# Another order of the same pieces on five engines, in the second phase of a hybrid attention and expert block

## The chip, the cores and the metric

The kernel runs on one core of a Trainium2 chip. Its time is the device time of one launch in microseconds; the median of three runs is quoted. A profile belongs to one further execution, with a time of its own.

## What is computed

The input x has 8 sequences of 512 tokens with 128 features, in fp32. Four layers are added to it one after the other, each behind a layernorm:

```python
x = x + _L0_attn_a_ref(_layernorm(x), ...)   # delta rule, 16 heads of 8
x = x + _L0_ffn_ref(_layernorm(x), ...)      # 8 experts, top 2, 128 -> 256 -> 128
x = x + _L0_attn_b_ref(_layernorm(x), ...)   # causal linear attention
x = x + _L0_ffn_ref(_layernorm(x), ...)      # the same experts
```

The linear attention maps queries and keys with phi = elu + 1, and carries a state S over chunks of tokens:

```python
A = jnp.einsum('bhid,bhjd->bhij', q, k) * mask
num = jnp.einsum('bhij,bhjd->bhid', A, v) + jnp.einsum('bhid,bhde->bhie', q, S)
den = jnp.sum(A, axis=-1) + jnp.einsum('bhid,bhd->bhi', q, z) + EPS
out = num / den[..., None]
```

The expert layer takes softmax(xt @ Wg), keeps the two largest weights of each token, scales them to sum 1, and adds relu(xt @ W1[e]) @ W2[e] of those two experts by these weights.

## The kernel before

The tokens are worked through in 8 chunks c of 64 tokens, which makes 512 rows of 128 features with the 8 sequences, in four row tiles of 128. An expert layer of one chunk is called a route r: r = 0 to 7 for the first expert layer, r = 8 + c for the second. A first phase, in loops, does the delta rule with routes 0 to 5; the change doesn't touch it. The second phase, from some 407 us on, does the rest. There each engine has a list of calls written out by hand (SP from L655, POOL from L988, ACT from L1459, PE from L2171, DVE from L3138). An engine works its list strictly from top to bottom, and the engines meet through semaphores alone. So a call that waits holds everything that stands below it in its engine's list.

Routes 0 to 5 and 15 are dense: all eight experts are computed for all rows (dense_up L2150 with the matmuls of L1824 to L1826, dense_down L2155, relu L1184 on ACT, dense_mix L2744 on DVE). Routes 6 to 14 are sparse, in groups (6), (7, 8), (9, 10), (11, 12) and (13, 14). For one of them:

- DVE ranks the logits (moe_rank, select), PE counts the rows of each expert by matmuls (place, L2082), DVE makes row numbers (rows, L3050), tables (table, L3076) and gates.
- POOL's scatter(r) (L961, eight indirect DMAs) writes each row to its expert's room in DRAM, s_xs. SP's pads(g) (L605) fills up the rooms with zeros.
- 56 pairs of tiles p follow, numbered through all groups; a group starts at p = 0, 8, 20, 32 and 44. SP's tile_load(p) fetches rows (L632) and weights (L635). PE turns them (tile_turn, L2109), ACT copies (tile_copy, L1349), PE multiplies by W1 (tile_up, L2118), ACT takes the relu (tile_relu, L1356), PE multiplies by W2 (tile_down, L2139), ACT copies the result to ys (tile_take, L1363), and SP writes it to s_ys (tile_store, L643).
- POOL's gather(r) (L976, eight indirect DMAs) fetches the rows back, DVE's combine(r) (L3134) adds them with their gates, and SP writes them out (store_sparse, L653).

Four waits of these pieces matter for the order. tile_take(p) waits until store(p - 4) has landed, since there are four ys buffers. tile_turn(p) waits for relu(p - 2), tile_down(p) for relu(p). gather(r) waits until every tile of its group is stored, and until the combine that read the same buffer two routes earlier is done:

```python
for b in range(len(ys)):
    pool.wait_ge(tile_stored[b], 16 * len([p for p in range(last + 1) if p % len(ys) == b]))
...
if k >= 2:
    pool.wait_ge(combined, 2 * (k - 1))
```

The linear attention of chunk c stands between the tiles: lin_turn, lin_project (L1874), lin_heads(c, half) on ACT (eight activations of L1316, which part the heads), lin_v (L1326), lin_ktok, lin_scores (L2011), lin_numer (L2042), lin_out and lin_state, lin_transpose, lin_project_out (L2079), then DVE's residual and norm, lin_rstdf on ACT (L1148), and moe_transpose, moe_xfT and moe_route (L1812) of route 8 + c. PE's warm(k) (L2148) are a few matmuls whose result nobody reads.

Of the kernel before, what the change touches and what calls it, by code (L numbers as in the profile page):

```python
# [82 lines left out]
def build(nc, d, out):  # L83
    with ExitStack() as ctx:
# [324 lines left out]
        def _(sp):  # L409
# [251 lines left out]
            tile_load(4)  # L661
            tile_load(5)
            load_mid(2)
            tile_load(6)
            tile_store(1)
            tile_store(3)
            tile_store(0)
            tile_store(2)
            tile_load(7)
            tile_store(4)  # L670
            pads(1)
            tile_load(8)
            tile_load(9)
            load_mid(3)
            tile_load(10)
            tile_load(11)
            tile_store(5)
            tile_store(6)
# [5 lines left out]
            tile_store(7)  # L684
            tile_store(9)
            load_mid(4)
            tile_load(16)
            tile_load(17)
            tile_load(18)
            tile_store(10)  # L690
            tile_store(11)
            tile_load(19)
            tile_store(13)
            pads(2)
            tile_store(14)
            tile_load(20)
            tile_store(12)
            tile_load(21)
            tile_store(15)
            load_mid(5)  # L700
            tile_load(22)
            tile_store(18)
            tile_store(17)
            store_sparse(6)
            tile_store(16)
            tile_store(19)
            tile_load(23)
            tile_load(24)
            tile_load(25)
            tile_store(20)  # L710
            tile_load(26)
            tile_load(27)
            tile_store(21)
            tile_load(28)
            tile_load(29)
            tile_load(30)
            store_sparse(7)
            tile_load(31)
            tile_store(22)
            load_mid(6)  # L720
            tile_store(25)
            tile_store(23)
            tile_store(24)
            pads(3)
            tile_store(27)
# [4 lines left out]
            load_mid(7)  # L730
            tile_load(35)
            tile_load(36)
            tile_store(28)
            tile_load(37)
            tile_load(38)
            tile_store(31)
            tile_store(32)
            tile_store(29)
            tile_load(39)
            tile_store(30)  # L740
            tile_load(40)
            tile_store(33)
# [12 lines left out]
            tile_store(39)  # L755
            tile_load(44)
            tile_load(45)
            tile_load(46)
            tile_load(47)
            tile_load(48)  # L760
            tile_store(42)
            tile_store(43)
            tile_load(49)
            tile_load(50)
            tile_store(45)
            tile_load(51)
            tile_store(44)
            tile_store(47)
            tile_load(52)
            tile_store(48)  # L770
            tile_store(46)
            tile_load(53)
            tile_load(54)
            tile_store(49)
            tile_load(55)
            store_sparse(9)
            tile_store(50)
            store_sparse(10)
            store_sparse(11)
            tile_store(51)  # L780
            store_sparse(12)
            tile_store(52)
            tile_store(53)
            tile_store(54)
            tile_store(55)
# [10 lines left out]
        def _(pool):  # L796
# [201 lines left out]
            gather(9)  # L998
            scatter(14)
            lin_keep(7)  # L1000
            gather(10)
            gather(11)
            gather(12)
# [4 lines left out]
        def _(act):  # L1008
# [456 lines left out]
            lin_heads(0, 1)  # L1465
            out_square(7)
            lin_ktok(0, 1)
            out_norm(7)
            lin_rstd(1)
            last_xf(7)  # L1470
            lin_xT(1)
            moe_xfT(7)
            tile_copy(0)
            tile_relu(0)
            moe_exp(7)
            tile_copy(1)
            tile_copy(2)
            lin_exp(1)
            tile_take(0)
            lin_outT(0)  # L1480
            tile_relu(1)
            lin_heads(1, 0)
            lin_rstdf(8)
            tile_copy(3)
            tile_relu(2)
            lin_v(1)
            tile_take(1)
            moe_xfT(8)
            tile_relu(3)
            lin_ktok(1, 0)  # L1490
            tile_copy(4)
            tile_take(2)
            lin_ktok(1, 1)
            lin_rstd(2)
            lin_heads(1, 1)
            moe_exp(8)
            tile_take(3)
            tile_relu(4)
            tile_copy(5)
            tile_copy(6)  # L1500
            lin_xT(2)
            tile_relu(5)
# [7 lines left out]
            lin_rstdf(9)  # L1510
            tile_take(6)
            tile_relu(7)
            lin_v(2)
            tile_take(7)
            moe_xfT(9)
            tile_copy(8)
            lin_heads(2, 1)
            lin_ktok(2, 0)
            tile_copy(9)
            moe_exp(9)  # L1520
            lin_ktok(2, 1)
            tile_relu(8)
            tile_relu(9)
            tile_take(8)
            tile_copy(10)
            lin_rstd(3)
            lin_xT(3)
            tile_relu(10)
            tile_copy(11)
            lin_exp(3)  # L1530
            tile_take(9)
            lin_outT(2)
            lin_heads(3, 0)
            tile_relu(11)
            tile_take(10)
            tile_copy(12)
            lin_rstdf(10)
            tile_copy(13)
            moe_xfT(10)
            lin_v(3)  # L1540
            tile_relu(12)
            lin_rstd(4)
            tile_take(11)
# [1838 lines left out]
```

## Time and profile before

| | |
|---|---|
| median of 3 runs | 747.1 us (744.14, 747.1, 747.98) |
| profiled execution | 748.12 us |
| span of its profile | 746.4 us, granted clock of PE 0.934 in the mean |
| busy: PE, DVE, ACT, POOL | 616.0, 596.5, 480.5, 470.4 us |
| HBM read, written | 45.47 MB, 27.53 MB |

The span is the stretch in which the engines work; the execution's time has what lies around it too. A busy share is a mean over the whole span, so the stages are looked at one by one below. A row of a timeline gives the start in us from the span's beginning, the duration, the engine and the line, the operation, and in brackets how long the engine stood idle just before and what ended that. SPq is SP's queue of DMA issues. PE's clock is given as a share of its full speed.

### The profile page before, as it was taken

How to read it: one execution, taken by the hardware profiler on the slowest of the kernel's cores; microseconds unless marked ns; L12 is line 12 of the kernel's file. 1: busy time of each engine (PE TensorE's matmuls, PEld its weight loads, DVE VectorE, ACT ScalarE, POOL GpSimd, SP SyncE). 2: the span in 40 equal slices, each digit the busy share in tenths (PEclk: the TensorE clock that was granted, in tenths of full speed). 3: DMA queues.
4: the chain of work that ended last, by engine and by line, in shares of the span. 5: the costliest groups of instructions: out<-in, count | busy, mean ns of one | idle time of the engine just before them, and what ended most of it. 6: DMA issues, size and time to landing. Idle time of an engine off the chain costs nothing.

```text
span 746.4 us, 17594 instructions
## 1 busy us (share of the span) xinstructions
PE 616.0 (83%) x5488; PEld 497.1 (67%) x5488; DVE 596.5 (80%) x1698; ACT 480.5 (64%) x1270; POOL 470.4 (63%) x494
## 2 busy tenths in 40 slices
PE   4827375897988979878677989989999999879897
PEld 3515153786876868757566668769877888767776
DVE  4499989899999999998977869879888797554335
ACT  3985658798898987956366658547574655463442
POOL 2028999699898998999738604435427614753434
PEclk9957676999999999999989999999999999998999
DMA  6241311303213122130010333446555645655632
GB/s 231 74 101 31 86 45 46 100 22 83 72 33 112 25 65 68 32 99 15 29 43 2 124 107 119 116 146 170 148 158 163 179 129 152 191 147 153 173 102 78
DMA packets 106767, 74.01 MB, mean 99 GB/s; under 512 B 44992, under 2 KB 94656, under 8 KB 106432
## 3 DMA queue, kind: packets, MB, share of 16 engines
q1 hardware_dynamic: 102080, 63.58, 29.6%
q0 software_dynamic: 4608, 9.45, 4.4%
q8 instruction: 41, 0.67, 0.4%
q14 instruction: 38, 0.31, 0.1%
HBM read 45.47 MB, written 27.53 MB: 98 GB/s over the span
## 4 chain that ended last, share of the span: by engine, by line
PE 27%; DVE 6%; SPq 5%; ACT 4%; issue 3%; DMA 3%; POOL 2%; DVEq 0%; ACTq 0%; POOLq 0%
PE bank L2139 5%; PE bank L2118 4%; PE bank L2042 3%; PE bank L2011 3%; PE bank L2167 2%; PE bank L1874 2%; PE bank L2109 1%; SPq L632 1%; SPq L635 1%; PE bank L1846 1%; ACT wv L1356 1%; POOL s_xs L961 1%; ACT prod_mem L1316 1%; PE bank L2048 1%; DMA hid<-in_w 1%
## 5 line engine op out<-in xcount | busy, mean ns | idle before, releaser
L1846 PE MATMUL bank<-w,hid 128*128 128x128 f32 x768 | 101.1, 288 | 24.6 <-DVE y_even L2730 13.1
L1846 PEld LDWEIGHTS bank<-w,hid 128*128 128x128 f32 x768 | 96.0, 202 | 34.7 <-ACT hid L1184 10.8
L893 POOL TENSOR_TENSOR oq_mem<-hist_mem,q_t 128x384 f32<-128x384 f32 (+1 forms) x96 | 101.5, 1099 | 0.0
L1184 ACT ACTIVATE hid<-bank 128x512 f32<-128x512 f32 x112 | 62.5, 595 | 35.4 <-PE bank L1826 34.7
L2139 PE MATMUL bank<-w,wv 128*128 x448 | 64.1, 287 | 12.0 <-ACT wv L1356 10.9
L2139 PEld LDWEIGHTS bank<-w,wv 128*128 128x128 f32 x448 | 56.1, 196 | 19.2 <-issue 18.8
L976 POOL DMA_INDIRECT qkv<-s_ys,back_at x32 | 30.4, 950 | 57.6 <-DMA s_ys<-q_t 43.3
L2598 DVE TENSOR_REDUCE hist_mem<-hist_mem 128x64 f32<-128x320 f32 x128 | 62.2, 486 | 3.4
L1754 PE MATMUL bank<-xnT_h,wtap_h 128*128 128x512 f32 x104 | 49.6, 477 | 14.8 <-DVE qkv L2552 5.9
L2588 DVE TENSOR_REDUCE u<-prod_mem 128x32 f32<-128x288 f32 x128 | 57.6, 450 | 3.4
L1824 PE MATMUL bank<-xT_h,w_h 128*128 128x512 f32 x112 | 50.9, 454 | 11.2 <-ACT hid L1184 11.0
L2992 DVE TENSOR_TENSOR hist_mem<-bank,causal 128x1024 f32<-128x1024 f32 x32 | 39.0, 1219 | 22.3 <-PE bank L2011 12.0
L2580 DVE TENSOR_TENSOR prod_mem<-hist_mem,bank 128x256 f32<-128x256 f32 x128 | 53.7, 419 | 3.9 <-ACT bank L1087 0.5
L2594 DVE TENSOR_TENSOR hist_mem<-u,bank 128x256 f32<-128x256 f32 x128 | 53.7, 419 | 3.5
L1316 ACT ACTIVATE prod_mem<-prod_mem,head_mask 128x256 f32<-128x256 f32 x128 | 52.8, 500 | 2.6 <-DVE prod_mem L2981 2.6
L961 POOL DMA_INDIRECT s_xs<-squares,row_at x32 | 30.8, 962 | 36.3 <-DVE row_at L3059 27.3
L961 POOL DMA_INDIRECT s_xs<-xf,row_at x40 | 38.7, 967 | 22.3 <-DVE row_at L3059 11.4
L1356 ACT ACTIVATE wv<-bank 128x512 f32<-128x512 f32 x56 | 33.5, 599 | 27.9 <-PE bank L2118 26.5
L976 POOL DMA_INDIRECT sig<-s_ys,back_at x40 | 39.0, 976 | 12.8 <-issue 11.0
L1754 PE MATMUL bank<-xnT_l,wtap_h 128*128 128x512 f32 x104 | 45.6, 438 | 0.0
L1754 PE MATMUL bank<-xnT_h,wtap_l 128*128 128x512 f32 x104 | 45.5, 438 | 0.0
L1826 PE MATMUL bank<-xT_h,w_l 128*128 128x512 f32 x112 | 45.2, 403 | 0.0
(302 smaller groups left out, 1755.2 us busy)
## 6 DMA issues: line engine op xcount, KB each, us to landing
hid<-in_w SPq DMA_DIRECT2D x72, 128.0 KB
s_qkv<-qkv SPq DMA_DIRECT2D x24, 256.0 KB, 2.6
pin<-s_xs SPq DMA_DIRECT2D x76, 64.0 KB
pin<-s_qkv SPq DMA_DIRECT2D x16, 256.0 KB, 2.8
kk<-in_w SPq DMA_DIRECT2D x30, 128.0 KB
s_ys<-q_p SPq DMA_DIRECT2D x28, 128.0 KB
s_ys<-q_t SPq DMA_DIRECT2D x28, 128.0 KB
s_xs<-zeros SPq DMA_DIRECT2D x40, 64.0 KB
```

Of the source, the lines that this page charges most:

```text
L893: tt(oq[:, :, j, :, 0:HD], s_at, bc(turned[:, n, j], 2, HD), ALU.mult).then_inc(o_part, 1)
L961: nc.gpsimd.indirect_dma_start(s_xs[g], bass.IndirectOffsetOnAxis(ap=row_at[:, k, s, j:j + 1], axis=0), xf_at[r % 2][:, j], None).then_inc ...
L976: nc.gpsimd.indirect_dma_start(gathered_at[k % 2][:, s, j], None, s_ys[g], bass.IndirectOffsetOnAxis(ap=back_at[:, k, s, j:j + 1], axis=0) ...
L1184: nc.scalar.activation(hid[:, e % 2, f], bank[:, ZB + f, :], ACT.Relu).then_inc(hid_ready, 1)
L1316: last = nc.scalar.activation(q_bd[:, h, part], phi_q[:, part], ACT.Copy, scale=head_mask[:, h:h + 1])
L1754: last = nc.tensor.matmul(out_bank, wt[:, k], x[:, :, times], start=(p == 0), stop=(p == len(passes) - 1))
L1846: last = nc.tensor.matmul(bank[:, y_bank(e, wide), tokens], hid[:, e % 2, f, tokens], w2[:, e, f], start=(f == 0), stop=(f == FC - 1))
L2139: last = nc.tensor.matmul(bank[:, XB, D * h:D * (h + 1)], hid_tile[p % 2][:, at:at + TILE], w2[:, bass.ds(experts[p][h], 1), f].rearrange( ...
L2580: tt(prod[:, n, :, :, 0:HD].rearrange("p a m d j -> p a m (d j)"), state_now.to_broadcast([128, BS // 2, HD * HD, 2]), bc(nw[2 * n // NB][ ...
L2588: red(u[:, n].rearrange("p m (a j) -> p a m j", j=2), prod[:, n].rearrange("p a m e j -> p (a m) j e"), AX_X, ALU.add).then_inc(step, 1)
L2594: tt(hist[:, n, :, :, 0:BS], bc(u[:, n], 2, HD), bc(k_now[2 * n // NB][:, :, t], 1, HD), ALU.mult).then_inc(step, 1)
L2598: red(hist[:, n + 1, :, :, BS], hist[:, n], AX_X, ALU.add).then_inc(step, 1)
```

## The change

The lists of the five engines in the second phase are put in another order. No call is added or left out, and no call's own code is changed; how many buffers there are and what waits for what stay as they were. Cut to the places that are spoken of below:

```diff
             (SP)
-            tile_load(41)
             tile_load(42)
-            store_sparse(8)
-            tile_store(34)
+            tile_load(43)
             tile_store(35)
             tile_store(36)
-            tile_load(43)
             tile_store(37)
+            pads(4)
+            tile_store(39)
+            store_sparse(8)
+            tile_store(40)
             tile_store(38)
-            pads(4)
-            tile_store(40)
-            tile_store(41)
-            tile_store(39)
             tile_load(44)
...
             (POOL)
+            lin_keep(5)
             scatter(11)
-            lin_keep(5)
+            scatter(12)
             gather(8)
-            scatter(12)
...
             gather(10)
+            gather(12)
             gather(11)
-            gather(12)
...
             (ACT)
             tile_take(4)
-            tile_relu(6)
             lin_exp(2)
             tile_copy(7)
+            tile_take(5)
             lin_outT(1)
-            tile_take(5)
             lin_heads(2, 0)
+            lin_v(2)
             lin_rstdf(9)
+            tile_relu(6)
...
             tile_copy(42)
+            lin_heads(7, 0)
             tile_relu(41)
...
             tile_relu(55)
+            moe_exp(15)
             tile_take(55)
             moe_expert(6, 0)
-            moe_exp(15)
...
             (PE)
-            warm(6)
             lin_numer(0, 2)
-            lin_numer(0, 3)
             moe_transpose(7)
-            tile_turn(0)
             moe_route(7)
             lin_project(1)
+            warm(6)
+            tile_turn(0)
+            lin_numer(0, 3)
             tile_up(0)
...
             lin_transpose(7)
-            tile_up(50)
             lin_project_out(7)
...
             tile_turn(52)
-            tile_up(51)
+            moe_transpose(15)
+            tile_turn(53)
             tile_up(52)
...
             dense_up(6, 6)
+            dense_up(6, 7)
             dense_down(6, 5)
             dense_down(6, 6)
-            dense_up(6, 7)
             dense_down(6, 7)
...
             (DVE)
+            combine(13)
             dense_mix(6, 4)
-            combine(13)
```

Three places in the lists as they are built. First ACT, around the first half of lin_heads of chunk 2 (L1316), with what each row waits for; L1363 is tile_take, L1356 tile_relu, L1309 lin_exp, L1349 tile_copy, L1342 lin_outT. Before:

```order
L1363 COPY q_p<-bank 128x256 [waits tile_stored_0,tile_y]
L1356 ACTIVATE wv<-bank 128x512 [waits tile_y,tile_z]
L1309 ACTIVATE phi_min<-phi_min 128x1024 [waits phi_low]
L1349 COPY sig<-bank 128x256 [waits tile_z,tile_turned]
L1342 COPY oq_mem<-bank 128x512 [waits lin_projected,lin_transposed]
L1363 COPY q_p<-bank 128x256 [waits tile_stored_1,tile_y]
L1316 ACTIVATE prod_mem<-prod_mem,head_mask 128x256 [waits phi_ready]
L1316 ACTIVATE prod_mem<-prod_mem,head_mask 128x256 x7
```

and with the change:

```order
L1363 COPY q_p<-bank 128x256 [waits tile_stored_0,tile_y]
L1309 ACTIVATE phi_min<-phi_min 128x1024 [waits phi_low]
L1349 COPY sig<-bank 128x256 [waits tile_z,tile_turned]
L1363 COPY q_p<-bank 128x256 [waits tile_stored_1,tile_y]
L1342 COPY oq_mem<-bank 128x512 [waits lin_projected,lin_transposed]
L1316 ACTIVATE prod_mem<-prod_mem,head_mask 128x256 [waits phi_ready]
L1316 ACTIVATE prod_mem<-prod_mem,head_mask 128x256 x7
L1326 COPY v_bd<-bank 64x64x8 [waits state_parts,v_projected]
L1326 COPY v_bd<-bank 64x64x8
L1148 ACTIVATE rstdf<-mvf,eps_ln 128x4 [waits mvf_ready]
L1150 ACTIVATE rstdf<-rstdf 128x4 [waits rstdf_log]
L1356 ACTIVATE wv<-bank 128x512 [waits tile_y,tile_z]
```

The L1356 row is relu(6): it stood ahead of lin_exp(2) and stands now behind the heads, lin_v(2) and the rstdf pair.

Second POOL, from gather(7) (the first L976 row) to the list's end; L951 is lin_keep, L961 scatter. Before:

```order
L976 DMA qkv<-s_ys,back_at 128x128 x8
L961 DMA s_xs<-squares,row_at 9216x128 x8
L951 TENSOR_TENSOR x_in<-x_b,bo_rows 128x512
L976 DMA sig<-s_ys,back_at 128x128 x8
L961 DMA s_xs<-xf,row_at 9216x128 x8
L951 TENSOR_TENSOR x_in<-x_b,bo_rows 128x512
L961 DMA s_xs<-squares,row_at 9216x128 x8
L976 DMA qkv<-s_ys,back_at 128x128 x8
L961 DMA s_xs<-xf,row_at 9216x128 x8
L951 TENSOR_TENSOR x_in<-x_b,bo_rows 128x512
L976 DMA sig<-s_ys,back_at 128x128 x8
L976 DMA qkv<-s_ys,back_at 128x128 x8
```

and with the change:

```order
L976 DMA qkv<-s_ys,back_at 128x128 x8
L951 TENSOR_TENSOR x_in<-x_b,bo_rows 128x512
L961 DMA s_xs<-squares,row_at 9216x128 x8
L961 DMA s_xs<-xf,row_at 9216x128 x8
L976 DMA sig<-s_ys,back_at 128x128 x8
L951 TENSOR_TENSOR x_in<-x_b,bo_rows 128x512
L961 DMA s_xs<-squares,row_at 9216x128 x8
L976 DMA qkv<-s_ys,back_at 128x128 x8
L951 TENSOR_TENSOR x_in<-x_b,bo_rows 128x512
L961 DMA s_xs<-xf,row_at 9216x128 x8
L976 DMA sig<-s_ys,back_at 128x128 x16
L976 DMA qkv<-s_ys,back_at 128x128 x16
```

scatter(12) (the second L961 row after the change) has gone ahead of gather(8); gather(12), in the buffer sig as gather(10) is, has gone ahead of gather(11) in qkv, so sixteen issues into sig now stand together. Before, three more rows (sig, qkv, sig of gathers 12 to 14) follow; with the change one (sig, gather(14)).

Third SP, from the load of pair 42 on; L643 is tile_store, L653 store_sparse(8), L618 to L635 a tile_load. Before, behind load(42):

```order
L635 DMA kk<-in_w 128x256
L653 DMA out_x<-oq_mem 128x512
L643 DMA s_ys<-q_t 128x2x128 x2
L643 DMA s_ys<-q_p 128x2x128
L618 TENSOR_LOAD oq_mem
```

and with the change, behind pads(4) and ahead of load(44):

```order
L643 DMA s_ys<-q_t 128x2x128
L653 DMA out_x<-oq_mem 128x512
L643 DMA s_ys<-q_p 128x2x128
L643 DMA s_ys<-q_t 128x2x128
L618 TENSOR_LOAD oq_mem
```

The two L643 rows of q_t before are store(34) and store(35); with the change store(34) stands ahead of load(42), and what stands around store_sparse(8) are the stores 39, 40 and 38.

## Rows read from the trace of the kernel before

**Rows 1.** Busy time by stretch: start:end, length, PE, PEld, DVE, ACT, POOL, clock, DMA, GB/s

```profile
441.40:641.40 200.00, 193.13 (x2717) 161.08 (x2715) 164.19 (x587) 118.06 (x291) 89.86 (x91) 1.00 0.51 147
...
641.40:715.40 74.00, 60.27 (x626) 52.36 (x626) 32.58 (x109) 32.93 (x80) 34.87 (x36) 0.93 0.59 172
...
715.40:746.40 31.00, 26.74 (x179) 23.11 (x178) 14.35 (x54) 10.06 (x18) 15.21 (x16) 1.00 0.20 64
```

**Rows 2.** PE's waits, 400 to 640 us: waited for, us in total, times, longest

```profile
PE bank L2139 <- ACT wv L1356: 4.1, 4, 1.7
```

**Rows 3.** PE's waits, 640 to 747 us

```profile
PE bank L2139 <- ACT wv L1356: 6.8, 8, 1.4
...
PE bank L2109 <- ACT wv L1356: 3.1, 1, 3.1
...
PE bank L2109 <- DMA hid<-in_w: 1.9, 2, 1.1
```

**Rows 4.** Chain of waits: start, us, what

```profile
437.83 3.60 PE bank L1874 x4
...
472.99 1.72 PE bank L1874 x4
...
683.27 0.78 DVE qk L3134 x3
```

**Rows 5.** Busy time by stretch, three stretches at the lower clock

```profile
438.00:440.00 2.00, 2.00 (x3) 0.93 (x4) 1.90 (x13) 0.00 (x0) 0.00 (x0) 0.50 0.53 132
...
650.00:652.00 2.00, 1.93 (x9) 1.94 (x10) 0.00 (x0) 0.89 (x3) 1.39 (x3) 0.50 0.84 233
...
670.00:676.00 6.00, 5.23 (x24) 4.94 (x24) 1.23 (x1) 0.97 (x2) 0.00 (x0) 0.50 0.43 128
```

**Rows 6.** PE's timeline at tile_turn(0): start, us, engine, line, operation [idle before <-releaser]

```profile
436.85 0.41 PE L2109 MATMUL bank<-ident,pin 128*128 128x128 f32 x2 [0.82 <-DMA kk<-in_w]
```

**Rows 7.** ACT's timeline: lin_heads(2,0) first half, lin_v(2), take(38)

```profile
478.80 3.31 ACT L1316 ACTIVATE prod_mem<-prod_mem,head_mask 128x256 f32<-128x256 f32 x8 [0.26 <-DVE prod_mem L2981]
...
483.18 1.26 ACT L1326 COPY v_bd<-bank 64x512 f32<-64x512 f32 x2
...
649.14 0.37 ACT L1363 COPY q_t<-bank 128x256 f32<-128x256 f32 x1 [3.52 <-DMA s_ys<-q_t]
```

**Rows 8.** SP's timeline: store(34) with store(35), and load(44)

```profile
643.89 1.02 SPq L643 DMA_DIRECT2D s_ys<-q_t  x2
...
661.84 1.26 SPq L632 DMA_DIRECT2D pin<-s_xs  x2
```

**Rows 9.** PE's timeline: tile_turn(41), lin_project(7), moe_route(15), last dense_down

```profile
650.07 0.69 PE L2109 MATMUL bank<-ident,y_even 128*128 128x128 f32 x2 [3.07 <-ACT wv L1356]
...
652.26 2.16 PE L1874 MATMUL bank<-rqk,wqk_b 128*128 128x512 f32 x4
...
712.07 0.64 PE L1812 MATMUL bank<-wg,xfT 128*64 128x8 f32 x16
...
740.97 2.05 PE L2167 MATMUL bank<-w,hid 128*128 128x128 f32 x16 [0.69 <-ACT hid L1184]
```

**Rows 10.** POOL's timeline: first issue of scatter(14) and of gather(11)

```profile
645.28 0.99 POOL L961 DMA_INDIRECT s_xs<-xf,row_at  x1 [0.30 <-issue]
...
680.22 0.94 POOL L976 DMA_INDIRECT qkv<-s_ys,back_at  x1 [13.79 <-DMA s_ys<-q_t]
```

**Rows 11.** DVE's timeline: combine(12), combine(14), mix 7

```profile
703.26 2.31 DVE L3134 SCALAR_TENSOR_TENSOR hist_mem<-sig,gate_of,hist_mem 128x128 f32<-128x128 f32 x8 [1.63 <-DMA sig<-s_ys,back_at]
...
740.26 2.31 DVE L3134 SCALAR_TENSOR_TENSOR o_T<-sig,gate_of,o_T 128x128 f32<-128x128 f32 x8 [0.19 <-DMA sig<-s_ys,back_at]
...
743.06 1.12 DVE L2754 SCALAR_TENSOR_TENSOR x<-bank,gate_now,x 128x128 f32<-128x128 f32 x4 [0.48 <-PE bank L2167]
```

More of the change, by code:

```diff
@@ L2341, in _ @@
+            tile_turn(22)
             tile_up(21)
-            lin_numer(4, 2)
-            lin_numer(4, 3)
-            lin_project(5)
+            lin_transpose(4)
             lin_state(4, 0)
+            lin_project_out(4)
+            tile_down(21)
+            lin_values(5)
+            lin_state(4, 1)
+            tile_up(22)
             tile_turn(23)
-            lin_transpose(4)
-            tile_down(21)
-            tile_up(22)
-            lin_project_out(4)
+            lin_scores(5, 0)
@@ L2365, in _ @@
+            lin_scores(5, 1)
+            place(12)
+            lin_numer(5, 0)
+            tile_down(25)
             tile_up(26)
-            tile_down(25)
-            lin_scores(5, 1)
-            lin_ktok(5, 0)
             tile_turn(27)
-            lin_ktok(5, 1)
-            place(12)
+            lin_scores(5, 2)
+            tile_up(27)
             tile_turn(28)
-            tile_up(27)
+            tile_down(26)
+            tile_turn(29)
             tile_up(28)
-            tile_down(26)
@@ L2376, in _ @@
-            lin_scores(5, 2)
-            tile_turn(29)
+            lin_scores(5, 3)
             tile_turn(30)
-            lin_numer(5, 0)
+            lin_numer(5, 1)
+            lin_turn(6)
+            lin_numer(5, 2)
+            lin_project(6)
+            lin_numer(5, 3)
+            lin_state(5, 0)
+            tile_down(27)
+            lin_transpose(5)
             tile_up(29)
-            tile_down(27)
-            lin_numer(5, 1)
-            lin_scores(5, 3)
+            lin_project_out(5)
@@ L2384, in _ @@
             tile_up(30)
-            lin_numer(5, 2)
-            lin_numer(5, 3)
-            lin_turn(6)
-            lin_state(5, 0)
-            lin_transpose(5)
-            tile_turn(31)
-            tile_down(28)
-            lin_project_out(5)
-            lin_project(6)
-            tile_down(29)
-            tile_turn(32)
-            tile_up(31)
-            lin_state(5, 1)
-            moe_transpose(13)
-            tile_up(32)
-            tile_turn(33)
-            lin_values(6)
-            moe_route(13)
@@ L2403, in _ @@
-            tile_down(30)
-            lin_scores(6, 0)
+            tile_down(28)
+            lin_state(5, 1)
+            lin_values(6)
+            lin_scores(6, 0)
+            tile_turn(31)
+            moe_transpose(13)
             lin_ktok(6, 0)
             lin_ktok(6, 1)
-            tile_down(31)
-            lin_scores(6, 1)
-            tile_up(33)
-            place(13)
-            lin_numer(6, 0)
-            lin_scores(6, 2)
-            tile_down(32)
+            moe_route(13)
@@ L2414, in _ @@
+            tile_down(29)
+            tile_up(31)
+            tile_turn(32)
+            tile_down(30)
+            lin_scores(6, 1)
+            lin_numer(6, 0)
+            place(13)
+            tile_turn(33)
+            lin_scores(6, 2)
+            tile_down(31)
             lin_numer(6, 1)
             lin_scores(6, 3)
-            tile_turn(34)
+            tile_up(32)
             lin_numer(6, 2)
             lin_numer(6, 3)
+            tile_turn(34)
+            tile_up(33)
+            lin_transpose(6)
@@ L2419, in _ @@
+            tile_down(32)
+            lin_project_out(6)
+            tile_up(34)
+            lin_state(6, 0)
+            tile_turn(35)
+            tile_turn(36)
             tile_down(33)
-            tile_turn(35)
-            lin_transpose(6)
-            tile_up(34)
-            lin_project_out(6)
             tile_up(35)
-            tile_turn(36)
+            moe_transpose(14)
+            tile_turn(37)
+            moe_route(14)
             tile_down(34)
-            lin_state(6, 0)
+            lin_turn(7)
@@ L2444, in _ @@
-            tile_up(39)
-            tile_up(40)
-            tile_turn(41)
-            tile_down(39)
-            lin_project(7)
-            tile_turn(42)
-            tile_down(40)
+            lin_project(7)
+            tile_turn(40)
+            tile_down(38)
+            tile_up(39)
+            tile_down(39)
+            tile_turn(41)
+            tile_up(40)
+            tile_down(40)
+            tile_turn(42)
+            lin_state(6, 1)
             tile_up(41)
+            tile_up(42)
@@ L2465, in _ @@
+            tile_turn(46)
             tile_up(45)
-            tile_turn(46)
+            tile_down(45)
+            lin_numer(7, 1)
+            tile_up(46)
             lin_scores(7, 2)
-            tile_up(46)
-            lin_numer(7, 0)
             tile_turn(47)
-            tile_down(45)
+            tile_up(47)
+            tile_turn(48)
+            tile_down(46)
+            lin_numer(7, 2)
+            tile_turn(49)
+            tile_up(48)
             lin_scores(7, 3)
-            lin_numer(7, 1)
```

646 lines of the change are left out of this document (318 added, 328 removed).

## The prediction

> **What bounds the kernel now.** I read the table of stages first, then PE's waits, then the chain of waits, and last the timelines of the five engines where a wait stood out. The change touches only the second phase, and there the stages have different limits. From 441.4 to 641.4 us PE is busy for 193.1 of 200 us [rows 1]: PE's own work sets the pace, and an edit counts there only if PE stands still for it. The longest of its waits there are four of tile_down for ACT's relu, 4.1 us together [rows 2]. From 641.4 (place(14)) to 715.4 (the last tile_down) PE is busy for 60.3 of 74 us [rows 1], 13.7 us idle: eight waits for a relu of 6.8 us (0.85 each), one of 3.1 us and two for tile loads [rows 3]. Here latencies through all engines set the pace. The dense end, 715.4 to 746.4, is a chain of PE, ACT and DVE. In the chain of waits of the stage before 441.4, lin_project(1) takes 3.60 us where lin_project of the next chunk takes 1.72 [rows 4]; its stretch has a granted clock of 0.50, the lower of the two levels (1.2 GHz), and so have two stretches of the tail [rows 5]. The profiled execution took 748.12 us (span 746.4), 1.0 above the median of the runs, 747.1. The sum is made against 748.12.
>
> **Start, up to 441.4.** Before, tile_turn(0) waited 0.82 us for its load [rows 6], and then lin_project(1) ran at half clock. Now lin_project(1) and warm(6) stand ahead of tile_turn(0), lin_numer(0,3) ahead of tile_up(0), and tile_down(0) six calls later, so the load has cover. If all of it goes, 3.60 - 1.72 = 1.9, 0.8 for the turn and 0.85 for the pair of up and down are won: -3.5. But moe_transpose(7) and moe_route(7), which wait for ACT, now stand ahead of lin_project(1) without warm(6) before them, and warm(6) was itself work that kept PE going. If the clock falls all the same and the two wait 1 us more, it is +1. I take -1.5, nearer to the gain, because the load's wait was the one just ahead of the slow piece.
>
> **Middle, 441.4 to 641.4.** PE is full, so most moved pieces cost nothing: PE's other work hides them, and if one is late, the next piece of PE is late by as much. Three of the four waits of tile_down (tiles 8, 17 and 20) had other work of ACT, mostly lin_heads, ahead of the relu, and that work stands elsewhere now; the fourth is that of tile 0, counted above: 4.1 - 0.85 = -3.3. Against it, tiles 13, 20 and 24 now have tile_down directly behind tile_up, with nothing for PE to do while ACT runs the relu: 3 x 0.85 = +2.5. On ACT, lin_heads(2,0), lin_v(2) and the lin_rstdf pair now stand ahead of relu(6). One half of lin_heads takes 3.31 us and lin_v 1.26 [rows 7], with the rstdf pair some 5 us. PE has about half of that to do between tile_up(6) and tile_down(6), so I take +2.5. The same shape stands at relu(22), behind lin_v(5): +1.3. Sum +3.0. Bounds: 0 if PE's pieces cover both, +6 if neither is covered (5 + 1.3 - 3.3 + 2.5, rounded up).
>
> **Tail, 641.4 to 715.4.** First the stall that goes. ACT's take(38) waited 3.52 us until store(34) had landed [rows 7], because its buffer of ys was still being written; SP issued store(34) at 643.89, behind load(41), load(42) and store_sparse(8) [rows 8]. relu stood behind take(38) on ACT, and PE's tile_turn waited 3.07 us [rows 9]; then its clock was 0.50 [rows 5]. Now store(34) stands ahead of load(42), two loads earlier, and the landing comes before take(38) needs it. Of what was done at 0.50 (1.93 + 5.23 us busy in the two stretches) half is lost, 3.6, and lin_project(7) with 2.16 against 1.72 [rows 4, 9] makes 4.0. Second, the load that comes sooner. SP reached load(44) at 661.84 [rows 8], behind store(41), and its rows come from scatter(14), whose eight issues began on POOL at 645.28 behind gather(9) [rows 10]. In the new order place(14) stands some 3 us of PE's work earlier, gather(9) waits for stores that are sent earlier, and load(44) no longer stands behind store(41). The two waits of PE for loads behind it, together 1.9 us with a longest of 1.1 [rows 3], become one of 1.1. Against that come new waits. Six tiles now have tile_down directly behind tile_up (39, 40, 43, 45, 54, 55): 6 x 0.85 = 5.1. Three single pieces wait for ACT (tile_up(47), lin_project_out(7), tile_up(55)): 2.5. moe_transpose(15) stands close behind lin_project_out(7), with DVE's residual and norm between them: 0.85. lin_heads(7,0), lin_v(7) and lin_heads(7,1) stand ahead of relu(41), (44) and (45): one half's 3.31 less a pair's 0.85, 2.5. With the load the new idle time is 5.1 + 2.5 + 0.85 + 2.5 + 1.1 = 12.0 us, where it was 13.7. So the term is -1.7 - 4.0 = -5.7. Bounds: -10, if the heads and half of the pairs are covered; -1.7, if the clock falls again.
>
> The rows show 0.50 behind each of PE's longer waits. The Trainium skill, TensorE: Matmul & The Clock Gate, section What's actually happening, says that the slow clock is the default and that activity releases it. By that rule a tail that keeps 12 us of gaps may fall back at other places; the term would then be its upper bound, -1.7, and the sum 4 us higher.
>
> **Dense end, from 715.4.** PE's order of ups and downs has one stall less: down 7 follows down 6 directly, where it waited 0.69 for its relu [rows 9]; I take 0.85 from PE's end. But DVE's combine(14) (2.31 us) stands between mix 6 and mix 7 as before [rows 11]. Before, combine(14) waited for its gathered rows, and mix 7 ended at 743.06 + 1.12 = 744.18. On the same scale down 7 now ends at 740.97 + 2.05 - 0.85 = 742.17 and down 6 one piece of 2.0 before it, at 740.2; mix 6 takes 1.12 to 741.3, combine(14) 2.31 to 743.6 and mix 7 1.12 to 744.8. That is +0.6; with a tenth or two for DVE's start behind PE I take +0.75. Bounds 0 and +1.6.
>
> **Sum.** -1.5 + 3.0 - 5.7 + 0.75 = -3.45, so 744.7 against 748.12, and 743.6 on the scale of the median 747.1. POOL's and SP's other moves cost nothing as long as SP stays ahead of the loads that PE needs; a load that came late would show as one of the waits of [rows 3]. A difference under 0.5% (3.7 us, so 743.4 to 750.8) can't be told from no change.
>
> **Rivals.**
> - *The middle shrinks too.* It would need the idle 6.9 us there (200 - 193.1) to be cut by half: -3.4 in place of +3.0, 743.6 - 6.4 = 737.2. For it: the old waits go at named places. Against: the new pairs are of the same kind. Chance 0.15. The Trainium skill, Perfetto Trace Analysis, section Identifying the Most-Contended Engine, says that matmul busy time is a poor measure and that the weight-load share tells the headroom; that share is 161.1 of 200, 81% [rows 1], so by this rule the stage has more room than its 97% suggest, and this rival is its case.
> - *The gain of the tail is given back by POOL's order.* gather(12) now runs ahead of gather(11). It may start only when combine(10) has read the same buffer, and that ended at 684.05 [rows 4], while gather(11) began at 680.22 [rows 10]: the sixteen issues end some 4 us later, and combine(11) and combine(12) both come behind them. Before, combine(12) ended at 705.57 [rows 11], and moe_route(15) at 712.71 [rows 9], whose logits DVE ranks behind combine(12): 7.1 us in hand, less the 5.7 that the tail gains, is 1.4. ACT's moe_exp(15) now stands ahead of take(55), so a late rank holds the last tile. If the gathers are 4 us late, most of the tail's gain goes: about 747. For: the order says it. Against: combine(10) may come earlier as well. It decides when gather(12) starts after 680. Chance 0.20.
> - *Slower: ACT holds PE behind lin_heads.* ACT works in order, and a relu behind a half of lin_heads is late by up to 3.31 us [rows 7]. I counted this for two tiles of the middle and one of the tail. If it holds at three places more, 3 x (3.31 - 0.85) = 7.4 comes on top: 751.0; at four 753.4. The decisive point is whether PE has less than a half of lin_heads to do between up and down. For: ACT is only 59% busy there (118.1 of 200), but its heads come in blocks. Against: ACT's order was moved together with PE's. Chance 0.20.
> - That the change does nothing at all, because every moved piece has cover (747), is part of the case above it.
>
> **How the numbers follow.** The forecast, with 743.6 and its own range 739.5 to 747 from the bounds of the two large terms, has 0.45; the rivals 0.15, 0.20 and 0.20. Range 736 to 751.5: it holds the first three cases and the near end of the slow one. Faster: half of the forecast's 0.45, the whole of the first rival and a little of the second, 0.42; slower 0.20; the same 0.38.
>
> **What would show it.** Right: lin_project(1) near 1.7 to 1.9 us; PE's wait of 3.07 for ACT at store(34) gone, with a clock near 1.0 around it; load(44) some 5 us sooner against place(14); the waits of tile_down for ACT as many as before or more. mix 7 ends 29 to 30 us after the dense part's first matmul. Wrong: stretches at 0.50 at new places in the tail, take(55) waiting for moe_exp(15), PE's waits behind ACT's lin_heads in the middle over 6 us together, or a wait for tile loads of more than 2 us.

## The result, and the profile after

The change makes the kernel slower. Its median is 758.26 us (753.96 to 760.72, 10 runs) against 744.14 us (741.14 to 747.98, 10 runs) of the kernel before beside it: a ratio of 1.0174, 95% interval [1.0144, 1.0205], some 13 us. The forecast was 743.6 us and the range ended at 751.5. The profiled execution took 759.15 us (span 757.4), 11.0 more than that of before.

First the same table of stages, with the columns of [rows 1]; the cuts lie at the same calls (behind tile_turn(1), at place(14), behind the last tile_down), and two short stretches follow that answer to [rows 5].

```profile
442.80:654.46 211.66, 198.00 (x2688) 163.03 (x2686) 162.56 (x577) 118.81 (x290) 93.73 (x95) 0.96 0.48 141
654.46:726.00 71.54, 59.69 (x651) 51.35 (x651) 36.12 (x123) 33.28 (x80) 30.59 (x32) 1.00 0.57 163
726.00:757.40 31.40, 26.38 (x179) 23.10 (x177) 13.37 (x49) 9.83 (x17) 15.10 (x16) 0.99 0.27 88
438.00:440.00 2.00, 2.00 (x8) 1.04 (x6) 1.64 (x9) 0.00 (x0) 0.00 (x0) 1.00 0.54 147
526.00:538.00 12.00, 12.00 (x104) 9.06 (x105) 5.11 (x18) 1.02 (x3) 4.41 (x5) 0.50 0.29 89
```

The middle is 211.7 us long where it was 200.0, though place(14), which ends it, now stands some 3 us of PE's work earlier. Its PE idle time went from 6.9 to 13.7 us, and its clock, 1.00 before, has a stretch of 12 us at 0.50. The tail is 2.5 us shorter and has no slow stretch in this execution. What comes ahead of lin_project(0), which the change doesn't touch, took some 2 us longer in this execution (411.26 for 409.17). So the loss is in the middle, where the forecast had the change at +3.0. PE's waits there (400 to 640 us, as in [rows 2]) and in the tail (640 to 757 us, as in [rows 3]):

```profile
PE bank L2139 <- ACT wv L1356: 10.8, 7, 3.8
```

```profile
PE bank L2139 <- ACT wv L1356: 9.1, 9, 1.9
```

tile_down now waits seven times for its relu in the middle, 10.8 us in all, where it was four times and 4.1. The longest stands in PE's and ACT's timelines, at tile pair 13:

```profile
520.92 0.61 PE L2118 MATMUL bank<-sig,kk 128*128 128x128 f32 x4
521.37 0.61 PE L2118 MATMUL bank<-sig,wv_part 128*128 128x128 f32 x4
525.79 2.07 PE L2139 MATMUL bank<-w,wv 128*128 x8 [3.81 <-ACT wv L1356]
528.22 1.99 PE L2011 MATMUL bank<-prod_mem,phi_k 64*64 64x256 f32 x16
```

```profile
521.39 0.59 ACT L1335 COPY hist_mem<-bank 128x512 f32<-128x512 f32 x1
521.87 3.30 ACT L1316 ACTIVATE prod_mem<-prod_mem,head_mask 128x256 f32<-128x256 f32 x8
525.07 0.59 ACT L1356 ACTIVATE wv<-bank 128x512 f32<-128x512 f32 x1
```

tile_up(13) is done at 521.98. ACT is then in lin_ktok(3,1) (L1335) and goes on with lin_heads(3,1), 3.30 us, before relu(13) comes at 525.07. PE has tile_down(13) next in its list and stands still. Behind the wait tile_down takes 2.07 us and lin_scores 1.99, where 1.15 and 1.09 are usual: the half clock. Three more waits of the middle are of the same shape (2.17 us at tile_down(6), 1.26 at tile_down(7), 1.66 at tile_down(19)); those of tiles 20 and 24 are 0.77, the price of tile_down directly behind tile_up with ACT free, which is called a pair's price below.

What the forecast had put on the start is there: lin_project(1) took 1.98 us instead of the 3.60 of [rows 4], with the clock at 1.00.

```profile
438.00 1.98 PE L1874 MATMUL bank<-rqk,wqk_b 128*128 128x512 f32 x4
```

### The profile page after: what moved, and what is told of

It reads as the page before. It is cut to its first block, busy times and chain, and to the rows that moved or that the text cites. A ratio compares the mean times of both kernels' runs of the same rounds, so it can differ in the third digit from the quotient of the medians.

```text
span 757.4 us, 17594 instructions
## 1 busy us (share of the span) xinstructions
PE 620.2 (82%) x5488; PEld 500.5 (66%) x5488; DVE 598.2 (79%) x1698; ACT 482.5 (64%) x1270; POOL 470.4 (62%) x494
## 4 chain that ended last, share of the span: by engine, by line
PE 34%; ACT 9%; DVE 4%; issue 2%; POOL 1%; DMA 1%; DVEq 0%; SPq 0%; ACTq 0%; POOLq 0%
PE bank L2139 7%; PE bank L2118 5%; PE bank L2042 4%; PE bank L2011 4%; ACT prod_mem L1316 3%; PE bank L1874 2%; PE bank L2109 2%; PE bank L2167 2%; ACT wv L1356 1%; PE bank L2048 1%; PE bank L1994 1%; PE bank L2079 1%; PE bank L1812 1%; PE bank L1803 1%; PE bank L2062 1%
## 5 line engine op out<-in xcount | busy, mean ns | idle before, releaser
L1846 PE MATMUL bank<-w,hid 128*128 128x128 f32 x768 | 103.2, 292 | 23.8 <-DVE y_even L2730 13.5
L1846 PEld LDWEIGHTS bank<-w,hid 128*128 128x128 f32 x768 | 98.3, 206 | 34.0 <-ACT hid L1184 11.3
L1824 PE MATMUL bank<-xT_h,w_h 128*128 128x512 f32 x112 | 50.2, 449 | 10.8 <-ACT hid L1184 10.5
L961 POOL DMA_INDIRECT s_xs<-xf,row_at x40 | 38.8, 971 | 32.1 <-DVE row_at L3059 19.4
L976 POOL DMA_INDIRECT qkv<-s_ys,back_at x32 | 30.5, 953 | 41.5 <-DMA s_ys<-q_t 18.4
L976 POOL DMA_INDIRECT sig<-s_ys,back_at x40 | 38.0, 949 | 27.0 <-DVE qk L3134 13.9
L1316 ACT ACTIVATE prod_mem<-prod_mem,head_mask 128x256 f32<-128x256 f32 x128 | 52.8, 501 | 2.5 <-DVE prod_mem L2981 2.5
L961 POOL DMA_INDIRECT s_xs<-squares,row_at x32 | 31.1, 972 | 37.2 <-DVE row_at L3059 28.4
L1356 ACT ACTIVATE wv<-bank 128x512 f32<-128x512 f32 x56 | 33.3, 597 | 32.3 <-PE bank L2118 32.0
L1825 PE MATMUL bank<-xT_l,w_h 128*128 128x512 f32 x112 | 44.8, 400 | 0.0
```

Source lines behind the costliest of these rows:

```text
L961: nc.gpsimd.indirect_dma_start(s_xs[g], bass.IndirectOffsetOnAxis(ap=row_at[:, k, s, j:j + 1], axis=0), xf_at[r % 2][:, j], None).then_inc ...
L976: nc.gpsimd.indirect_dma_start(gathered_at[k % 2][:, s, j], None, s_ys[g], bass.IndirectOffsetOnAxis(ap=back_at[:, k, s, j:j + 1], axis=0) ...
L1316: last = nc.scalar.activation(q_bd[:, h, part], phi_q[:, part], ACT.Copy, scale=head_mask[:, h:h + 1])
L1846: last = nc.tensor.matmul(bank[:, y_bank(e, wide), tokens], hid[:, e % 2, f, tokens], w2[:, e, f], start=(f == 0), stop=(f == FC - 1))
```

## The experiments

The ratios are to the kernel before, run beside each; the interval is the 95% one, and 0.13% are 1 us.

**relu(13) back ahead of the heads.** On ACT:

```diff
+            tile_relu(13)
             lin_ktok(3, 1)
             lin_heads(3, 1)
-            tile_relu(13)
```

> One call moved on ACT: relu(13) ahead of lin_ktok(3,1) and lin_heads(3,1). Theory (ACT's heads hold PE, and the clock falls behind the long wait): PE's 3.81 us at tile_down(13) becomes about 0.8, the stretch at 0.50 from 525.8 to 538.5 us goes (some 6 us), together -9 us, ratio to before about 1.005. Rival (the wait only moves on, to lin_scores(3,2) that needs the later heads): 0 to -2 us, ratio 1.015 to 1.018. Rival (the fall of the clock has another cause than the wait): -3 us, the slow stretch stays.

Measured: 1.0100 [1.0063, 1.0136], some 5.5 us less than the change. PE's timeline and the stretch that answers to the slow one, then a stretch of the tail:

```profile
520.98 1.15 PE L2139 MATMUL bank<-w,wv 128*128 x8 [0.77 <-ACT wv L1356]
```

```profile
515.00:532.00 17.00, 16.23 (x231) 13.77 (x231) 13.99 (x63) 10.95 (x28) 10.10 (x12) 1.00 0.61 168
674.00:694.00 20.00, 18.12 (x144) 14.80 (x144) 4.85 (x15) 7.30 (x18) 8.77 (x10) 0.57 0.53 146
```

The wait is a pair's 0.77 and the clock holds: in the middle the expected 9 us are gone (place(14) stands 10.6 us earlier in this trace, 1.6 of which it had from its first phase). But in this execution the clock fell in the tail, whose order is untouched, for most of 20 us. So the stretch in the tail, absent in the first profile of the change, comes and goes between executions. The median gains 5.5 us, less than the 9 us of the middle in this trace. The mean granted clock of the six runs is 0.931, for 0.930 in the runs of the change, though the slow stretch of the middle is gone from the trace. So the clock seems to have been lower elsewhere in these runs; where, only the profiled one shows.

**Filler in the wait.** 14 matmuls that nobody reads, between tile_up(13) and tile_down(13) on PE; they are work beyond the kernel's own.

```diff
             tile_up(13)
+            warm(1)
             tile_down(13)
```

> PE gets 14 matmuls that nobody reads (the calls of warm(1), about 3.2 us) between tile_up(13) and tile_down(13); ACT's order stays as in the change. Theory: the wait for relu(13) stays as an end (tile_down(13) starts when it did), but PE is busy meanwhile and the granted clock stays at 1.0: -6 us, ratio about 1.009. Rival (the clock falls for another reason): 0 us, slow stretch in the same place.

Measured: 1.0098 [1.0059, 1.0138].

```profile
522.79 0.61 PE L2118 MATMUL bank<-sig,wv_part 128*128 128x128 f32 x4
523.15 3.45 PE L2148 MATMUL bank<-xT_h,w_h 128*128 128x512 f32 x14
527.22 1.15 PE L2139 MATMUL bank<-w,wv 128*128 x8 [0.61 <-ACT wv L1356]
```

```profile
522.00:538.00 16.00, 15.39 (x195) 12.34 (x195) 10.45 (x47) 8.43 (x21) 7.07 (x8) 1.00 0.48 137
```

tile_down(13) starts 3.8 us behind the end of tile_up(13), as in the change, yet the kernel is some 5.7 us faster, and the clock is 1.00 over the stretch. So the half clock behind the wait is a cost of its own, beside the wait. That PE's standing still brings the clock down there is shown, since only work of PE in the gap was added; the mean granted clock of the six runs rose with it, from the change's 0.930 to 0.937. Which of the two weighs more can't be read from the medians: the run above, without the wait, gains no more.

**relu(6) and relu(7).** On ACT:

```diff
+            tile_relu(6)
             lin_heads(2, 0)
             lin_v(2)
             lin_rstdf(9)
-            tile_relu(6)
+            tile_relu(7)
             lin_ktok(2, 0)
...
-            tile_relu(7)
```

> Two calls moved on ACT: relu(6) ahead of lin_heads(2,0), relu(7) ahead of lin_ktok(2,0). Theory: PE's waits of 2.16 us at tile_down(6) and 1.26 us at tile_down(7) fall below 0.5 together, and the pieces at half clock between them too: -4 us, ratio about 1.012. Rival (the heads, 0.7 us later, hold lin_scores(2,0) instead): 0 to -1 us.

Measured: 1.0120 [1.0070, 1.0169], 4 us less than the change, as the theory had it. Both waits are gone from the trace; one of 0.62 us for lin_v(2) is left in their place. In that trace the middle is shorter still, since the clock came back sooner behind tile_down(13) (rows below, at the changed kernel once more); whether that is the edit's doing isn't shown.

**All four.** The two edits above and relu(19) ahead of lin_heads(4,1):

```diff
+            tile_relu(19)
             lin_heads(4, 1)
...
-            tile_relu(19)
```

> Four calls moved on ACT: relu(6), relu(7), relu(13) as in the two runs before, and relu(19) ahead of lin_heads(4,1). Theory: the parts add up, -9 - 4 - 1 = -14 us, ratio about 0.999, and since the tail and the start of the change are shorter than before's, down to 0.995. Rival (the waits move on): ratio over 1.010.

Measured: 1.0026 [0.9994, 1.0057]. The four calls on ACT take 1.48% of the 1.74% away, 11 us. The expected 14 us, and a kernel faster than before, were not reached. Of PE's waits at tile_down in the middle 2.7 us are left, none over a pair's price:

```profile
PE bank L2139 <- ACT wv L1356: 2.7, 4, 0.8
```

With relu(19) the rival came true: its wait of 1.66 us only moved on. lin_scores now waits for the half of lin_heads that relu(19) went ahead of, and the lin_numer behind it another 0.27 for lin_ktok:

```profile
550.37 1.09 PE L2011 MATMUL bank<-prod_mem,phi_k 64*64 64x256 f32 x16 [1.24 <-ACT prod_mem L1316]
```

**One of the four calls alone, in the kernel before.** On ACT:

```diff
-            tile_relu(6)
             lin_exp(2)
...
             lin_heads(2, 0)
             lin_rstdf(9)
+            tile_relu(6)
```

> The kernel before with one call moved on ACT, as the change has it: relu(6) behind lin_heads(2,0) and lin_rstdf(9). Theory: PE's wait of some 2 to 3 us appears at tile_down(6), and nothing makes it up: +2.5 to +4 us, ratio 1.003 to 1.005. Rival (the pieces of PE behind it hide it): 0, ratio 1.000 to 1.001.

Measured: 1.0072 [1.0042, 1.0101], 5.4 us for one call, more than expected.

```profile
484.50 2.07 PE L2139 MATMUL bank<-w,wv 128*128 x8 [3.68 <-ACT wv L1356]
```

The wait is 3.68 us instead of 2.17, and the piece behind it runs at half clock. ACT's lin_heads(2,0) starts when DVE has made its input from lin_project(2); here, and then with the change:

```profile
480.15 3.30 ACT L1316 ACTIVATE prod_mem<-prod_mem,head_mask 128x256 f32<-128x256 f32 x8 [0.26 <-DVE prod_mem L2981]
```

```profile
477.91 3.30 ACT L1316 ACTIVATE prod_mem<-prod_mem,head_mask 128x256 f32<-128x256 f32 x8 [0.27 <-DVE prod_mem L2981]
```

From the end of lin_project(2) PE has 4.8 us of work up to tile_down(6) here (476.06 to 480.82) and 7.4 in the change's order (474.13 to 481.51), though here it has more to do between tile_up(6) and tile_down(6). So the hand-over that counts runs through all three engines. Moving a relu behind a half of lin_heads is enough by itself to make this kernel slower; nothing later makes it up.

**Start, middle and tail taken apart.** Four kernels have on each of the five engines the order of one kernel up to a point and that of the other from there on. The tail alone is the change's order from about 600 us on, on SP against before:

```diff
             tile_load(40)
-            tile_store(33)
             tile_load(41)
-            tile_load(42)
-            store_sparse(8)
+            tile_store(33)
             tile_store(34)
+            tile_load(42)
+            tile_load(43)
```

The middle alone has, for one, the change's order of ACT around relu(6):

```diff
-            tile_relu(6)
...
             lin_heads(2, 0)
+            lin_v(2)
             lin_rstdf(9)
+            tile_relu(6)
```

The start alone, for one, on PE against before:

```diff
-            warm(6)
...
             lin_project(1)
+            warm(6)
+            tile_turn(0)
```

> The change's order in the start (what had begun by 447 us in its own trace) and from about 600 us on; between them the order of before, on all five engines. Theory (the middle is what makes the change slow; its start and tail are gains as the two traces differ): start -1.9, tail -5.5, ratio 0.990 to 0.993. Rival (the tail's gain is the luck of one execution, since the clock falls there in some executions of either kernel): ratio 0.997 to 1.002.

> The order of before up to about 600 us, that of the change from there on. Theory: -5.5 us of the tail alone, ratio 0.992 to 0.995, and 2 us above the kernel with the changed start. Rival (luck of one execution): 0.998 to 1.002.

> The order of before up to 447 us and again from about 600 us on; between them the change's order. Theory: the whole loss and none of the gains: +13 to +15 us, slower than the change itself or like it, ratio 1.017 to 1.022. Rival (the middle's waits are made up later, the loss sits in the joint between middle and tail): ratio under 1.010.

> The change's order in the start alone (what had begun by 447 us in its trace), all the rest in the order of before, on all engines. Theory: the start is a gain by itself, since lin_project(1) no longer runs at half clock and PE's waits for tile_turn(0) and tile_down(0) go: -2 to -4 us, ratio 0.994 to 0.997. Rival (what the start gains is waited for again in the middle, for loads or ACT): ratio 0.999 to 1.001.

| order of the change in | ratio to before | interval |
|---|---|---|
| start alone | 0.9948 | [0.9914, 0.9981] |
| tail alone | 1.0051 | [1.0025, 1.0077] |
| start and tail | 0.9993 | [0.9972, 1.0015] |
| middle alone | 1.0264 | [1.0223, 1.0305] |

The start came out as its theory had it, start and tail together as the rival had it; the tail is above both of its ranges and the middle above its theory's. The start is a gain, 3.9 us. The tail is none: alone it costs 3.8 us. Its trace has waits of PE that before's has not, 2.9 us together: lin_project(6) 0.7, lin_transpose 0.4 and lin_project_out(5) 0.7 where the two orders are joined, which the change itself hasn't, and place(14) 1.1, which it has. Another 0.5 is the dense end. The middle alone is worse than the whole change, but its joint shows two waits for DVE that neither kernel has:

```profile
628.77 0.72 PE L2062 MATMUL bank<-v_bd,hist_mem 128*64 128x72 f32 x16 [2.13 <-DVE hist_mem L3012]
633.01 1.11 PE L1803 MATMUL bank<-ident,squares 128*128 128x128 f32 x4 [3.52 <-DVE squares L2539]
```

So this run gives the sign of the middle and an upper bound (2.6% are 19.7 us, less those 5.6 some 14), not its size. The size comes from the others: 1.74% and the 0.52% that the start gives make some 2.3%; less the tail's 0.5%, 1.75% or 13 us fall to the middle. The kernel with start and tail together says the same: 1.0174 less 0.9993 is 1.81%. The intervals leave some 3 us either way.

Whether the tail's gain in the first two profiles was the order's is seen from its length, place(14) to the last tile_down, in kernels whose clock stayed up: before's order (the kernel with the start alone) and the change's (the one with the tail alone), in this order:

```profile
641.62:709.96 68.34, 56.12 (x627) 48.83 (x627) 32.68 (x109) 32.91 (x80) 33.57 (x35) 1.00 0.65 182
```

```profile
644.97:716.76 71.79, 59.94 (x650) 51.41 (x651) 36.14 (x123) 33.32 (x81) 30.59 (x32) 1.00 0.58 160
```

The latter has those 3 us more of PE's work in it, since place(14) stands earlier; less these it is 68.8 against 68.3. At an equal clock the two tails are the same. The profile of before, with 74.0 us, had slow stretches in its tail [rows 5]; the one here, of the same order, has none. Nor has it the stall of 3.07 us at tile_turn(41) [rows 9]:

```profile
647.02 0.40 PE L2109 MATMUL bank<-ident,y_even 128*128 128x128 f32 x2
```

That turn waits 0.76 us in the kernel with relu(6) alone moved, and not at all in the one with the middle alone, both with before's order there. So the stall too comes and goes with the order as it was.

**store(34) alone, in the kernel before.** On SP:

```diff
+            tile_store(34)
             tile_load(42)
             store_sparse(8)
-            tile_store(34)
```

> The kernel before with one call moved on SP: store(34) ahead of load(42), as the change has it. Theory of the prediction: the wait of 3.07 us goes and the clock holds behind it: -3 to -6 us, ratio 0.992 to 0.996. Rival (the tail's length is set elsewhere, the idle time only moves, as the idle sums of 13.7 and 13.0 us in the two traces suggest): ratio 0.998 to 1.001.

Measured: 0.9999 [0.9971, 1.0028]. The stall of [rows 9] is gone, and another of the same length stands three tiles later; PE's timeline:

```profile
668.74 0.66 PE L2109 MATMUL bank<-ident,pin 128*128 128x128 f32 x2 [3.03 <-DMA hid<-in_w]
671.00 0.66 PE L2109 MATMUL bank<-ident,pin 128*128 128x128 f32 x2 [1.60 <-DMA hid<-in_w]
```

```profile
668.00:676.00 8.00, 4.88 (x20) 4.25 (x21) 0.44 (x1) 1.62 (x4) 0.00 (x1) 0.52 0.53 151
```

PE now waits 3.03 us for load(44) instead of 3.07 for take(38), and 1.60 for the next load; the clock is low again behind it. The median gains nothing. Since the stall is absent or short in other traces of before's order, it isn't shown that the waits for the loads took its place.

**The changed kernel once more.** No edit, one profiled execution.

> The changed kernel once more, for one look. Theory: the wait of 3.81 us at tile_down(13) is there again to a tenth, and the length of the stretch at 0.50 behind it differs from the first look (12 us), as it was short behind the same wait in another kernel. Rival: the slow stretch is as long as in the first look, within 1 us.

Measured: 758.26 us, the wait at tile_down(13) again 3.81 us. The stretch behind it:

```profile
526.00:534.00 8.00, 8.00 (x86) 5.05 (x86) 2.58 (x8) 0.37 (x1) 2.36 (x3) 0.50 0.31 89
534.00:540.00 6.00, 6.00 (x84) 5.26 (x85) 5.09 (x24) 2.98 (x7) 4.48 (x6) 0.98 0.22 68
```

Slow to 534 us, some 8 us instead of 12, and behind the same wait in the kernel with relu(6) and relu(7) moved less still (clock 0.72 in the 6 us from 518 and 1.00 from 524 on):

```profile
518.00:524.00 6.00, 3.83 (x26) 2.75 (x26) 0.00 (x0) 2.52 (x7) 0.00 (x0) 0.72 0.61 171
524.00:534.00 10.00, 10.00 (x188) 8.43 (x184) 8.40 (x32) 2.98 (x7) 5.84 (x7) 1.00 0.30 87
```

The wait repeats to a hundredth; its price in the clock does not, 12 us and 8 us at 0.50 in two executions of the same kernel.

**A version that beats both.** The kernel with the start alone, and relu(8) directly behind lin_heads(2,1), relu(20) ahead of copy(21), store(34) ahead of load(42):

```diff
             lin_heads(2, 1)
+            tile_relu(8)
...
-            tile_relu(8)
...
+            tile_relu(20)
             tile_copy(21)
-            tile_relu(20)
...
+            tile_store(34)
             tile_load(42)
             store_sparse(8)
-            tile_store(34)
```

> The kernel of the run before with three more calls moved: on ACT relu(8) directly behind lin_heads(2,1) and relu(20) ahead of tile_copy(21), on SP store(34) ahead of load(42). Theory: PE's waits of 1.65 us at tile_down(8) and 3.07 us at tile_turn(41) go, and with the latter a stretch at half clock in some executions: -4 to -7 us on top of the start, ratio 0.985 to 0.991. Rival (the tail is bound by POOL's rows and SP's loads): only -1.5 us on top, ratio 0.992 to 0.996.

Measured: 0.9932 [0.9897, 0.9967], 743.5 us in the median beside 747.3 of before, and so about 2.4% under the change. That is in the rival's range, not in the theory's. Against the start alone (0.9948 [0.9914, 0.9981]) the difference is inside both intervals, so what the three calls add isn't shown. In its trace the wait of tile 8 is gone and that of tile 20 is 0.42 us instead of 1.05, but a tile_down 5 us ahead of place(14) waits 1.29 us for ACT's take; the tail has waits for loads, 1.8 us each at the turns 44 and 45.

## Why the prediction was wrong

**The middle was mis-sized, and that is the failure.** The step "three tiles (13, 20 and 24) now have tile_down directly behind tile_up, with nothing for PE to do while ACT runs the relu: 3 x 0.85 = +2.5" took a pair's price as that of the wait. It is that only where ACT is free. Tiles 20 and 24 cost 0.77 each; tile 13 cost 3.81, since lin_ktok(3,1) and lin_heads(3,1) had gone ahead of relu(13) on ACT. The diff of ACT shows that as plainly as the one at relu(6), which I did price (2.5 us, measured 2.17). I looked at PE's list for pairs and at ACT's list for heads, and didn't lay the two beside each other for each tile. tile_down(7) (1.26 us, relu(7) behind moe_xfT(9) and the copies) and tile_down(19) (1.66, behind lin_heads(4,1)) are the same omission; at tile_down(22) I priced 1.3 and 0.33 came. The waits behind lin_heads at tiles 6, 13 and 19 make 7.6 us together, more than the 6 us that the prediction had named as a sign of being wrong.

**The clock was priced in the tail and not in the middle.** The term for the middle had no half clock, because the rows of before show 1.00 over its 200 us. But the waits that I put there were of the kind behind which the tail's rows show 0.50. That the rows show 0.50 behind each of PE's longer waits was misread as well: tile_down(8), with the longest wait of [rows 2], ran at the full clock in before's profile, while lin_project(1) was slow behind a wait of 0.82 [rows 6].

```profile
491.34 1.15 PE L2139 MATMUL bank<-w,wv 128*128 x8 [1.65 <-ACT wv L1356]
```

So the length of a wait alone doesn't give its price. With filler in the gap the kernel is 5.7 us faster while the late tile stays late; the late relus, with the clock behind them, make the middle some 13 us worse, not 3: the four moved back together win 11 us.

**The tail's -5.7 was half right in one execution and wrong for the kernel.** The idle time came out as forecast, 71.54 - 59.69 = 11.9 us for 12.0, and the waits at tile_down(41), at lin_project_out(7), moe_transpose(15) and at the pairs are there with 1.91, 0.7, 1.0 and 0.77 us. The sum was partly luck: the waits for relus are 9.1 us for 7.6, those of the single pieces 1.6 for 2.5, and no load is waited for, where 1.1 was put. And before's own order has 12.2 us idle in the kernel with the start alone (68.34 - 56.12), so the -1.7 isn't the order's either. The -4.0 of the term was the half clock of one profiled execution of before, taken as if it belonged to the order. The clock falls in the tail in some executions of either order (0.57 over 20 us in the run with relu(13) moved, 1.00 in the one with the tail alone). And the stall of store(34), absent or short in three other traces of before's order, is worth nothing by itself: 0.9999 with store(34) moved.

By the rule of the Trainium skill, TensorE: Matmul & The Clock Gate, section What's actually happening, which I had weighed against the tail, a tail with 12 us of gaps may fall back to the slow clock at other places: the run with relu(13) moved agrees, with 0.57 from 674 to 694 us, the first profile of the change with 1.00 over its tail does not, and the filler agrees for the middle.

**The start** was forecast at -1.5 and gives -3.9 [-6.4, -1.4] us; lin_project(1) shows its step right: it takes 1.98 to 1.99 us in all nine traces with the change's start and 3.67 to 3.78 in all five with before's, so this slow stretch did belong to the order. From place(6) to place(8) before's start takes 47.6 to 48.5 us (before and three kernels), the changed one 45.5 (three kernels with before's order behind it). That makes 2 to 3 us; the forecast lies inside the interval. **The dense end** was forecast at +0.75 and is +0.5: dense_up(6,0) to the end of mix 7 took 755.21 - 725.99 = 29.2 us against 28.7, with combine(14) between the last two mixes as it was said, in DVE's timeline:

```profile
750.82 1.13 DVE L2754 SCALAR_TENSOR_TENSOR x<-bank,gate_now,x 128x128 f32<-128x128 f32 x4 [0.66 <-PE bank L2167]
751.87 2.30 DVE L3134 SCALAR_TENSOR_TENSOR o_T<-sig,gate_of,o_T 128x128 f32<-128x128 f32 x8
754.09 1.12 DVE L2754 SCALAR_TENSOR_TENSOR x<-bank,gate_now,x 128x128 f32<-128x128 f32 x4
```

**The rivals.** The slower one, ACT holding PE behind lin_heads, was the right mechanism with 0.20; it named 751 to 753.4 us and lacked the clock. "The middle shrinks too" fell: that stage's weight-load share is 77% now (163.0 of 211.7) and the time went up, so the share fell because PE waited. The Trainium skill, Perfetto Trace Analysis, section Identifying the Most-Contended Engine, takes that share for the engine's headroom; whether there was room in the middle no run here shows, since none made it clearly shorter as a whole. POOL's order at gather(12) did not hold the last tile; no wait for it shows among PE's waits.

Not settled: of the change's 1.74%, 0.26% [-0.06, 0.57] are left with the four relus moved, while its start alone gives -0.52%. The tail's +0.5% and PE's other waits in the middle, such as the 1.24 us at lin_scores, cover that within the intervals, but they weren't tried one by one.

## What to carry to other kernels

Where two engines pass a piece back and forth and each works its list in order, lay the lists side by side for each hand-over: what stands between the two halves on the one engine must be at least as long as what stands ahead of the middle part on the other, counted from when that work's own input comes. Putting the short piece first can make the long one's reader wait instead, as at tile 19. A pair's price from a trace (0.77 us here) holds only where the other engine was free; one long piece ahead of the short one (3.3 us) becomes the price. And a stall or a slow stretch of the clock in one profile belongs to that execution until a second one shows it: compare stages at an equal clock before a term is made of it.

## What the runs showed of the hardware that was not expected

The same wait of 3.81 us at tile_down(13) was followed by about 12 and 8 us at a granted clock near 0.50 in two executions of the change, and by under 4 us in one of the kernel with relu(6) and relu(7) moved. Filling the gap with 3.45 us of matmuls that nobody reads kept the clock at 1.00 and was worth about 5.7 us, though the piece behind it started no sooner.
